# Evictions one unit later on VectorE and ScalarE, three probability slots and six context stages in a two-layer attention kernel

## The diff under test

VectorE does the low halves of a step's jobs one step later, after the next unit's minimum, and the low half of a probability two steps after its minimum in place of one. ScalarE does the high half of unit n-1's probability after the exponential and the jobs of step n, in place of ahead of them. The slots become three, the DMA that moves unit n is issued two steps after it in place of one, and GpSimd spreads queries one step later. All six context tiles have a stage of their own, loaded at once when an item begins. The job lists of three kinds of items are shifted so that no step has three jobs.

```diff
-KRING, HL, KP = 5, 3, 768
+KRING, PS, HL, KP = 5, 3, 3, 768
...
-        return k3 + [(2, "ctxT", x, 0), (3, "ctxT", x, 1), (3, "ctxT", x, 2), (4, "ctxT", x, 3), (5, "ctxT", x, 4),
+        return k3 + [(3, "ctxT", x, 0), (3, "ctxT", x, 1), (4, "ctxT", x, 2), (4, "ctxT", x, 3), (5, "ctxT", x, 4),
...
-        slots = sb("slots", [ST, 2, M])
+        slots = sb("slots", [ST, PS, M])
...
-        shared_rows = sb("rows", [P, 5 * D])
+        shared_rows = sb("rows", [P, 8 * D])
...
-            return shared_rows[0:MP, (2 + t % 3) * D:(3 + t % 3) * D]
+            return shared_rows[0:MP, (2 + t) * D:(3 + t) * D]
...
-                    if t >= 3:
-                        sp.wait_ge(s["job_full"], plan.index["ctxT", k, t - 3] + 1)
...
-                            for t in range(3):
+                            for t in range(MT):
                                 load_ctx(k + 1, t)
-                        if 4 <= i < 7:
-                            load_ctx(k + 1, i - 1)
...
-                    if 1 <= n <= NU:
-                        move(n - 1)
+                    if 2 <= n < NU + 2:
+                        move(n - 2)
...
 # ScalarE
                 for n in range(plan.total):
-                    if 1 <= n <= NU:
-                        probability_high(n - 1)
                     if n < NU:
                         exponential(n)
...
                     for r in plan.at[n]:
                         high_part(r)
+                    if 1 <= n <= NU:
+                        probability_high(n - 1)
...
 # VectorE
-                    if n >= 2:
-                        dve.wait_ge(s["p_lo"], n - 1)
+                    if n >= PS:
+                        dve.wait_ge(s["p_lo"], n - PS + 1)
...
                     if n < NU:
                         masked_minimum(n)
-                    if 1 <= n <= NU:
-                        probability_low(n - 1)
...
-                    for r in plan.at[n]:
+                    for r in plan.at[n - 1] if n else ():
                         low_part(r)
+                    if 2 <= n < NU + 2:
+                        probability_low(n - 2)
...
 # GpSimd
-                    for r in plan.at[n]:
+                    for r in plan.at[n - 1] if n else ():
                         if jobs[r][0] == "Q":
```

More of the change, by code:

```diff
@@ L159, in job_steps @@
                      (6, "wT", x, 5), (7, "wT", x, 6), (7, "wT", x, 7), (8, "K", x, (0, 0)), (8, "wT", x, 8),
[L160 to L163, removed]
+                     (9, "K", x, (0, 1)), (9, "wT", x, 9), (10, "wT", x, 10), (10, "wT", x, 11),
+                     (11, "wT", x, 12), (11, "wT", x, 13), (12, "wT", x, 14), (12, "wT", x, 15), (13, "xT", x, 0),
+                     (13, "xT", x, 1), (14, "Q", x, 0), (14, "K", x, (1, 0)), (15, "K", x, (1, 1)), (15, "V", x, 0)]
     late = [(26, "xT", x, 0), (27, "xT", x, 1), (28, "Q", x, 0), (29, "Q", x, 1), (30, "Q", x, 2)]
     if k == L0_ITEMS:
-        steps = [(s, "V", k, 2 + s) for s in range(4)] + [(4, "K", k, (2, 0)), (5, "K", k, (2, 1))] + outs
-        steps += [(8, "Q", k, 2), (9, "K", k, (3, 0)), (10, "K", k, (3, 1)), (11, "Q", k, 3)]
+        steps = [(s, "V", k, 1 + s) for s in range(5)] + [(5, "Q", k, 1)] + outs
+        steps += [(7, "K", k, (2, 0)), (8, "K", k, (2, 1)), (8, "Q", k, 2), (9, "K", k, (3, 0)), (10, "K", k, (3, 1)), (11, "Q", k, 3)]
         steps += [(14, "K", x, (0, 0)), (15, "K", x, (0, 1)), (16, "V", x, 0), (17, "V", x, 1), (18, "K", x, (1, 0)),
@@ L302, in ctx_stage @@
         def ctx_stage(t):
-            return shared_rows[0:MP, (2 + t % 3) * D:(3 + t % 3) * D]
+            return shared_rows[0:MP, (2 + t) * D:(3 + t) * D]
         def wt_stage(c):
-            return shared_rows[:, (2 + c % 4) * D:(3 + c % 4) * D] if c % 4 < 3 else arena[:, 11776:12288]
+            return shared_rows[:, (2 + c % MT) * D:(3 + c % MT) * D]
         def mask_of(k):
@@ L394, in attention_layers @@
                  "small", "late_loaded", "scaled", "norm_scaled", "q_zeroed", "hl_zeroed", "experts_loaded"]
-        names += [f"moved{i}" for i in range(HL)] + [f"ctx_loaded{i}" for i in range(3)]
-        names += [f"piece{i}" for i in range(9)] + [f"wt_loaded{i}" for i in range(4)]
+        names += [f"moved{i}" for i in range(HL)] + [f"ctx_loaded{i}" for i in range(MT)]
+        names += [f"piece{i}" for i in range(9)] + [f"wt_loaded{i}" for i in range(MT)]
         with Sems(nc, names) as s, nc.Block() as block:
@@ L416, in load_ctx @@
                 def load_ctx(k, t):
-                    if t >= 3:
-                        sp.wait_ge(s["job_full"], plan.index["ctxT", k, t - 3] + 1)
                     b = plan.items[k].b
                     rows = a["ctx_1024"][b, t * MP:(t + 1) * MP, :]
-                    sp.dma_start(ctx_stage(t)[0:112, :], rows[0:112, :]).then_inc(s[f"ctx_loaded{t % 3}"], 16)
-                    sp.dma_start(ctx_stage(t)[112:MP, :], rows[112:MP, :]).then_inc(s[f"ctx_loaded{t % 3}"], 16)
+                    sp.dma_start(ctx_stage(t)[0:112, :], rows[0:112, :]).then_inc(s[f"ctx_loaded{t}"], 16)
+                    sp.dma_start(ctx_stage(t)[112:MP, :], rows[112:MP, :]).then_inc(s[f"ctx_loaded{t}"], 16)
                 def load_x(k):
@@ L453, in load_wt @@
                     n, i = wt_pieces[c]
-                    if c >= 4:
-                        sp.wait_ge(s["job_full"], plan.index["wT", L0_ITEMS, c - 4] + 1)
-                    sp.dma_start(wt_stage(c), w[1][n][i * P:(i + 1) * P, :]).then_inc(s[f"wt_loaded{c % 4}"], 16)
+                    if c >= MT:
+                        sp.wait_ge(s["job_full"], plan.index["wT", L0_ITEMS, c - MT] + 1)
+                    sp.dma_start(wt_stage(c), w[1][n][i * P:(i + 1) * P, :]).then_inc(s[f"wt_loaded{c % MT}"], 16)
                 def load_residual(k):
@@ L503, in _ @@
                 load_piece(1)
-                for t in range(3, MT):
-                    load_ctx(0, t)
                 for c in range(2, len(pieces)):
@@ L523, in _ @@
                             load_x(k + 1)
-                            for c in range(3):
+                            for c in range(MT):
                                 load_wt(c)
                         if i == 3:
-                            sp.wait_ge(s["job_full"], plan.index["Q", k, 3] + 1)
-                            load_wt(3)
                             load_parts(k + 1)
@@ L531, in _ @@
                             load_mask(k + 1)
-                        if 4 <= i < 10:
+                        if 5 <= i < 10:
                             for c in (2 * i - 4, 2 * i - 3):
@@ L613, in job @@
                     if kind == "ctxT":
-                        pe.wait_ge(s[f"ctx_loaded{j % 3}"], 32 * (2 * (k // 2) + j // 3 + 1))
+                        pe.wait_ge(s[f"ctx_loaded{j}"], 32 * (k // 2 + 1))
                         for t in range(KT):
@@ L624, in job @@
                     elif kind == "wT":
-                        pe.wait_ge(s[f"wt_loaded{j % 4}"], 16 * (j // 4 + 1))
+                        pe.wait_ge(s[f"wt_loaded{j % MT}"], 16 * (j // MT + 1))
                         for t in range(KT):
@@ L742, in exponential @@
                         act.wait_ge(s["p_lo"], n - 3)
-                    nc.scalar.activation(slots[:, n % 2, :], slots[:, n % 2, :], ACT.Exp, bias=mins[:, n % 4:n % 4 + 1],
+                    nc.scalar.activation(slots[:, n % PS, :], slots[:, n % PS, :], ACT.Exp, bias=mins[:, n % 4:n % 4 + 1],
                                          scale=-1.0, accum_out=sums[:, n % 4:n % 4 + 1]).then_inc(s["exp_done"], 1)
@@ L752, in probability_high @@
                         act.wait_ge(s[f"moved{n % HL}"], 16 * (n // HL))
-                    nc.scalar.activation(hl[:, n % HL, 0, 0:M], slots[:, n % 2, :], ACT.Copy,
+                    nc.scalar.activation(hl[:, n % HL, 0, 0:M], slots[:, n % PS, :], ACT.Copy,
                                          scale=rnorm[:, n % 4:n % 4 + 1]).then_inc(s["p_hi"], 1)
@@ L864, in masked_minimum @@
                         dve.wait_ge(s["mask_ready"], k - L0_ITEMS + 2)
-                    if n >= 2:
-                        dve.wait_ge(s["p_lo"], n - 1)
+                    if n >= PS:
+                        dve.wait_ge(s["p_lo"], n - PS + 1)
                     nc.vector.tensor_tensor_reduce(
-                        out=slots[:, n % 2, :].rearrange("p (c n) -> p c n", c=2),
+                        out=slots[:, n % PS, :].rearrange("p (c n) -> p c n", c=2),
                         in0=ps_ring[0:ST, 2 * (n % 2):2 * (n % 2) + 2, 0:MC],
@@ L876, in probability_low @@
                     dve.wait_ge(s["p_hi"], n + 1)
-                    nc.vector.scalar_tensor_tensor(out=hl[:, n % HL, 1, 0:M], in0=slots[:, n % 2, :],
+                    nc.vector.scalar_tensor_tensor(out=hl[:, n % HL, 1, 0:M], in0=slots[:, n % PS, :],
                                                    scalar=rnorm[:, n % 4:n % 4 + 1], in1=hl[:, n % HL, 0, 0:M],
@@ L935, in _ @@
                         masked_minimum(n)
```

(20 more changed lines are left out.)

## What the kernel has to compute

```python
def _L0_xattn_ref(query, key, value, mask, Wq, bq, Wk, bk, Wv, bv, Wo, bo):
    ...
    q = q / jnp.sqrt(jnp.asarray(q.shape[-1], q.dtype))
    logits = jnp.einsum('bhne,bhme->bhnm', q, k)
    logits = logits + -10000000000.0 * (1.0 - mask)
    attn = jax.nn.softmax(logits, axis=-1)
    ctx = jnp.einsum('bhnm,bhme->bhne', attn, v)
    ...
    return jnp.dot(ctx, Wo) + bo

def _L0_ffn_ref(...):
    s_len, bsz, d_model = x.shape
    cap = s_len // n_head                      # 8 // 16 = 0: no token is routed
    ...
    outs = jnp.zeros_like(t).at[b_ids, tok].add(ao)
    y = t + outs
    ...
    yn = (y - mu) * jax.lax.rsqrt(var + 1e-05) * ln_g + ln_b

def _L1_xattn_ref(...):                        # heads of 32, integer mask
    ...
    scores = jnp.where(mask[:, None, :, :] == 0, jnp.float32(-1000000000.0), scores)
    attn = jax.nn.softmax(scores, axis=-1)
    ...

x = x + jnp.tanh(g_xattn[0]) * _L0_xattn_ref(_layernorm(x, axis=-1), ctx_1024, ctx_1024, ...)
x = x + jnp.tanh(g_ffn[0]) * _L0_ffn_ref(_layernorm(x, axis=-1), ...)
x = x + jnp.tanh(g_xattn[1]) * _L1_xattn_ref(_layernorm(x, axis=-1), ctx_1024, ctx_1024, ...)
x = x + jnp.tanh(g_ffn[1]) * _L1_ffn_ref(_layernorm(x, axis=-1), ...)   # top 2 of 8 experts
return x
```

## Baseline

| what | value |
|---|---|
| time, median of three | 2744.62 us |
| the profiled execution | 2743.19 us, span 2741.4 us |
| granted TensorE clock, mean | 0.895 |
| TensorE busy | 2151.0 us (78%) |
| VectorE busy | 1754.9 us (64%) |
| ScalarE busy | 1520.6 us (55%) |
| GpSimd busy | 921.5 us (34%) |

### Profiler output for the unedited kernel

The page is one execution under the profiler, slowest core; times in us unless marked ns, Lnnn a source line. Parts: engine busy times, 40 slices in busy tenths (PEclk is TensorE's granted clock), DMA queues, the critical chain, the costliest instruction groups (busy, mean ns, idle before and its releaser), DMA issues. The chain is left out here.

```text
span 2741.4 us, 40006 instructions
## 1 busy us (share of the span) xinstructions
PE 2151.0 (78%) x14428; PEld 1320.9 (48%) x14428; DVE 1754.9 (64%) x2988; ACT 1520.6 (55%) x2618; POOL 921.5 (34%) x1928
## 2 busy tenths in 40 slices
PE   4778879697987969788787767677768686579999
PEld 2445555454554545455454444444445444344444
DVE  3767766666676766767767666666767676545332
ACT  2666566665656666566656566666666666522000
POOL 1132524335252433525344433424243424220000
PEclk8889999898998989899899888988979798789999
DMA  5354544544544354543754656564646554620001
GB/s 147 88 101 101 96 100 78 124 78 102 101 93 103 77 124 79 105 96 76 175 113 95 147 106 130 93 144 91 139 100 129 119 106 94 123 92 31 31 0 54
DMA packets 751489, 272.94 MB, mean 100 GB/s; under 512 B 713128, under 2 KB 719272, under 8 KB 749248
## 3 DMA queue, kind: packets, MB, share of 16 engines
q1 hardware_dynamic: 745680, 269.06, 46.0%
q10 hardware_dynamic: 5616, 1.38, 0.3%
HBM read 70.90 MB, written 23.30 MB: 34 GB/s over the span
## 5 line engine op out<-in xcount | busy, mean ns | idle before, releaser
L743 ACT ACTIVATE A_slots<-A_slots,A_mins 112x750 f32<-112x750 f32 x512 | 469.3, 917 | 426.0 <-DVE A_mins L867 424.4
L753 ACT ACTIVATE A_hl<-A_slots,A_rnorm 112x750 f16<-112x750 f32 x512 | 470.9, 920 | 310.0 <-POOL A_rnorm L988 289.0
L877 DVE SCALAR_TENSOR_TENSOR A_hl<-A_slots,A_rnorm,A_hl 112x750 f16<-112x750 f32 x512 | 518.0, 1012 | 154.0 <-ACT A_hl L753 152.8
L986 POOL TENSOR_SCALAR A_rnorm<-A_sums 112x1 f32<-112x1 f32 x512 | 115.5, 226 | 1158.2 <-ACT A_slots L743 1147.7
L867 DVE CUSTOM_DVE_ANT_0 A_slots<-ps_ring,A_neg 112x750 f32<-112x750 f32 x512 | 479.2, 936 | 18.5 <-PE ps_ring L575 1.2
L835 DVE SCALAR_TENSOR_TENSOR A_kk<-ps_tr,A_bk,A_kk 64x375 f16<-64x375 f32 x384 | 233.7, 609 | 232.9 <-ACT A_kk L734 230.0
L641 PE MATMUL ps_tr<-A_cT,arena 128*128 128x375 f16 x768 | 260.6, 339 | 75.4 <-DVE A_kk L835 53.0
L574 PE MATMUL ps_ring<-A_kk,arena 128*112 128x375 f16 x512 | 190.1, 372 | 164.5 <-DVE A_mins L867 164.1
L988 POOL TENSOR_TENSOR A_rnorm<-A_rnorm,A_minus_one 112x1 f32<-112x1 f32 x512 | 291.1, 569 | 42.6
L595 PE MATMUL ps_pv<-A_pt,A_v 128*64 128x224 f16 (+3 forms) x4608 | 291.7, 290 | 8.5 <-DMA A_pt<-A_hl 8.5
L595 PEld LDWEIGHTS ps_pv<-A_pt,A_v 128*64 128x64 f16 (+3 forms) x4608 | 242.4, 115 | 69.5 <-issue 52.1
(11 more groups left out here) (149 smaller groups left out, 3666.7 us busy)
## 6 DMA issues: line engine op xcount, KB each, us to landing
ctx_parts<-A_cT SPq DMA_DIRECT2D x8, 1500.0 KB, 6.0
A_cT<-ctx_parts SPq DMA_DIRECT2D x8, 1500.0 KB, 8.0
A_rows<-in_ctx_dram SPq DMA_DIRECT2D x48, 224.0 KB
A_pt<-A_hl SPq DMA_TRANSPOSE x512, 3.5
arena<-_ffn_expert_weights_dram SPq DMA_DIRECT2D x8, 1024.0 KB, 6.4
A_rows<-in_x_dram SPq DMA_DIRECT2D x16, 448.0 KB, 4.3
x_after<-A_rows SPq DMA_DIRECT2D x16, 448.0 KB, 3.4
A_rows<-x_after SPq DMA_DIRECT2D x16, 448.0 KB, 4.1
```

Of the source, the lines that this page charges most:

```text
L743: nc.scalar.activation(slots[:, n % 2, :], slots[:, n % 2, :], ACT.Exp, bias=mins[:, n % 4:n % 4 + 1], scale=-1.0, accum_out=sums[:, n % 4 ...
L753: nc.scalar.activation(hl[:, n % HL, 0, 0:M], slots[:, n % 2, :], ACT.Copy, scale=rnorm[:, n % 4:n % 4 + 1]).then_inc(s["p_hi"], 1)
L877: nc.vector.scalar_tensor_tensor(out=hl[:, n % HL, 1, 0:M], in0=slots[:, n % 2, :], scalar=rnorm[:, n % 4:n % 4 + 1], in1=hl[:, n % HL, 0, ...
```

## Timing with the edit

Change in run time: -3.9%.

The changed kernel takes 2637.61 us (2634.77 to 2641.14, four executions) against 2744.14 us before on the same chip: a ratio of 0.9606, with a 95% interval of 0.9585 to 0.9627. It is faster by 107 us, and slower than the forecast range of 2370 to 2600 us. The profiled execution has a span of 2635.4 us.

What follows compares the result with a forecast made beforehand. The prediction took layer 1 to be bound by the ring of one unit, with no engine full. 2745 - 210 (layer 1) - 65 (context stages) - 10 (rest of layer 0) gave about 2460 us, range 2370 to 2600.

Steps and rivals of the forecast that it cites:

- the ring of one unit: Layer 1: minimum, exponential, reciprocal, high half, then next exponential bound it; breaking this takes 1040 us to about 830, minus 210.
- VectorE's share rise to 86%: Layer 1: VectorE, then setting the pace, goes from 69% to about 86% busy, so 960 us become about 765.
- Context stages: Layer 0: six stages remove TensorE's waits for context rows, 80.9 us in all, of which some 65 us is kept.
- The rest of layer 0: Layer 0: other relief, largely given back by banks freed a minimum later; gain of 0 to 60 us, 10 likeliest.
- late bank freeing: Layer 0: banks are freed a minimum later, so the job after a two-job step waits 2.2 us, partly hidden.
- the prediction's slower case: Layer 0 stalls 2.2 us after about 112 two-job steps (250 us), layer 1 gains only 180, stages 60: 2755 us; chance 0.04.
- The experts keep their time: Experts: their time was claimed to stay unchanged, so they add no term to the sum.

## Review

### Why the direction was right and the size wrong

The kernel became faster, 2744.1 to 2637.6 us, because in layer 1 VectorE no longer waits for ScalarE's high half of a projection job in the same step: it does the low half of the job one step later, behind the next unit's minimum (the late low half). With this one piece put back in both layers, the kernel takes 2656.5 us; put back in layer 0 alone, 2559.2 us. So late low halves are worth 97 us in layer 1, most of the 152 us that layer 1 won (1007.7 to 856.1 us from its first minimum to its last), and they cost the kernel 78 us in layer 0. That is the main cause of the outcome: one reordering that pays in one layer and is paid for in the other.

**Layer 1, 210 us by breaking the ring of one unit: it won 152 us, and the step that was named gave the smaller part.** The prediction named the ring of minimum, exponential, reciprocal and high half, broken by the late halves of the probabilities and the third slot, and VectorE as the engine that sets the pace afterwards. With these in place and the job low halves in their own step, layer 1 won only 46 us (1007.7 to 961.8). A second ring was left: minimum, exponential, a job's high half, its low half, the next minimum. In six sequences of layer 1 VectorE then waited 150 us for the high halves of the same step's jobs, and the exponential 179 us for the minimum; in the changed kernel it is 5 and 67 us. The prediction had read such a wait, ahead of the key low half, but did not name its remedy, and counted late low halves only as a cost of layer 0. In this the direction was in part luck. What late low halves bring without the other parts was not run.

The size missed too. The prediction let VectorE's share rise to 86% over a layer of 1040 us, and the layer is 1008 us long. In those six sequences the share went from 69% (526 of 765 us) to 83% (524 of 635), which saved 131 us where 86% would have saved some 153. The first sequence saved 4.5 us (142.7 to 138.2) and the last 16.5. In the first, TensorE had been busy for 111 us and is now for 114, as the new job lists put one value and one query job more there. That VectorE sets the pace now is not shown: in the six, TensorE is as full (519 of 635 us), and VectorE waits 48 us for its scores and 31 us for ScalarE's high half.

**Context stages, 65 us kept of 80.9: the step failed.** TensorE's wait for context rows fell only to 43.1 us. The loads stand in the queue behind the store of the residual that uses the same rows, so TensorE still waits 4.4 to 6.0 us for six of the seven contexts that layer 0 loads, and not for the first, which has no such store ahead of it. And with twelve loads in a row ahead of the transposes, ScalarE's high half waited 61.8 us in layer 0, where it had not waited for this before, for buffers that the held transposes had not freed. With the transposes issued ahead and the loads two tiles a step, that wait fell to 0.2 us and the kernel took 2611.1 us; the wait for context rows stayed.

**The rest of layer 0, a gain of 0 to 60 us, 10 the likeliest: the step failed in sign, and it is the largest part of the miss.** The cost of late bank freeing was seen, but it was set off against other relief, as if the two came out even. It cost 89 us: with the low halves of the jobs back in their own step, layer 0 took 1236.9 us, against 1325.7 changed and 1278.1 before, so that all the rest, the stages included, had brought 41 us. TensorE's waits for a free bank had risen from 164 to 206 us, and fell to 144. The price per step with two jobs came out at 0.7 to 1.0 us (2.7 us over 4 such steps in one half of a sequence, 9.7 over 10 in the other), not the 2.2 us with which the prediction's slower case reached 250 us. Together, layer 0 lost 48 us where 75 had been counted as won; these 123 us, with the 58 us too many in layer 1 and less the 4 us that the start won, are within 1 us the distance of 178 us from 2460 to 2637.6 us.

**The experts keep their time: right.** From the last minimum to the end the kernel took 357.8 us before and 359.6 after.

### What to carry to other kernels

Putting an eviction behind the next unit's work takes a wait off the evicting engine and puts its length on the buffer that the eviction frees. Here it paid in the layer with about one job a step, and cost in the layer with up to two jobs a step on two buffers; the layers differ in more than that, and no run varied the jobs or the buffers alone. A change that acts on several stages should be switchable by stage, and each stage be timed by itself: here late low halves in layer 1 alone gave 2559 us, in both layers 2638. When a shallow ring is fed by DMAs, count what stands ahead of them in the issuing queue, a store that waits for its return above all, before more loads are put there.

### What the runs showed that was not expected

GpSimd's small instructions stretch beside one of VectorE's. In the changed kernel, GpSimd and VectorE in layer 1:

```profile
1703.64 0.88 POOL L977 TENSOR_SCALAR A_rnorm<-A_sums 112x1 f32<-112x1 f32 x1 [3.55 <-ACT A_slots L734]
...
1706.66 0.22 POOL L977 TENSOR_SCALAR A_rnorm<-A_sums 112x1 f32<-112x1 f32 x1 [1.50 <-ACT A_slots L734]
1706.97 1.28 POOL L979 TENSOR_TENSOR A_rnorm<-A_rnorm,A_minus_one 112x1 f32<-112x1 f32 x1
```

```profile
1703.43 1.00 DVE L868 SCALAR_TENSOR_TENSOR A_hl<-A_slots,A_rnorm,A_hl 112x750 f16<-112x750 f32 x1
...
1706.82 1.00 DVE L868 SCALAR_TENSOR_TENSOR A_hl<-A_slots,A_rnorm,A_hl 112x750 f16<-112x750 f32 x1
```

The scaling of a sum takes 0.22 us when it runs beside the minimum or a job's low half, but 0.88 us where the probability's low half (line 868) runs; the power takes 0.57 us elsewhere and 1.28 us there. Between 1560 and 2190 us, 80 of 192 scalings took over 0.3 us: 74 of them ended 0.08 or 0.09 us after line 868 did, and 6 as long after a conversion of the mask (line 956). Before the change, scaling and low half overlapped there by at most 0.1 us, and every scaling took 0.22 us. The Trainium skill, "GPSIMD Engine Reference", section "Specifications", says that GpSimd shares its SBUF interfaces with VectorE and is in contention with VectorE instructions that have two SBUF inputs; the trace agrees, since line 868 reads two tiles in SBUF, the minimum and the job low halves one in PSUM. It cost little here: the high half waits 39.0 us for the reciprocal in the whole execution, where it waited 289 us before.

The granted clock changed as well: in six sequences of layer 1 it was 0.85 before and 0.92 after, as a mean over its levels of 1.2 and 2.4 GHz, and TensorE's busy time for the same work fell from 560 to 519 us. The prediction's sum had no term for this. What raised the clock, and how much of the gain it carries, is not shown: it was 0.90 with the job low halves back in their own step in layer 0 alone (645 us for the six), and 0.90 with them back in both layers (722 us).
